# Every second probability eviction moves to ScalarE, one scaling moves to VectorE, and a drain loop starts two heads earlier

### What is the reference?

```python
# per core: x (2048, 1024), 16 heads of 64, window of 512 keys
q, k, v = split(x @ W_qkv + b_qkv)
q, k = layernorm(q), layernorm(k)              # over each head's 64
scores = q @ k.T / 8, masked to 0 <= row - col < 512
x1 = layernorm(x + softmax(scores) @ v @ W_out + b_out)
n = x1 * rsqrt(mean(x1**2) + 1e-6)
s = 127 / clip(max(abs(n)), 1e-5)
out = layernorm(x1 + (round(n * s) / s) @ (w_int8 * weight_scale).T + bias)
```

### What was edited?

Three things. In `stage_transpose`, the eviction of an odd unit (odd head) is a ScalarE copy followed by a ScalarE fence, in place of a VectorE copy. In the attention loop the thunks are drawn from head 0 on, not from head 2 on. In `t6`, `x * scale + 256.5` is one VectorE tensor_scalar, in place of a ScalarE activation that VectorE waited for; its constant column in `cst` goes.

```diff
@@ stage_transpose
             dst = probsT[u % 4].ap()[:, 0:w]
-            W("vector", "sPE", vPE_av_u.get(u - 4, 0))
-            vDV_pt_u[u] = ("sDV", pt_evac(dst, w, vPE))
+            if u % 2 == 1:
+                W("scalar", "sPE", vPE_av_u.get(u - 4, 0))
+                W("scalar", "sPE", vPE)
+                INC("scalar", "sAC", lambda e, dst=dst, w=w: e.activation(
+                    out=dst, in_=ptb[:, 0:w], func=AF.Copy))
+                v = FAC()
+                G["ptev"] = ("sAC", v)
+                vDV_pt_u[u] = ("sAC", v)
+            else:
+                W("vector", "sPE", vPE_av_u.get(u - 4, 0))
+                vDV_pt_u[u] = ("sDV", pt_evac(dst, w, vPE))
             expPEgate[u + 4] = vPE
@@ attn_half
-                if h >= 2:
-                    drain_chain(1)
+                drain_chain(1)
@@ t6
-                W("scalar", "sDV", vDV_fsc[p])
-                W("scalar", "sDV", G["sqf"])
-                G["ryact"] = INC("scalar", "sAC", lambda e: e.activation(
-                    out=ry.ap(), in_=x1b[p % 2].ap(), func=AF.Identity,
-                    scale=L[:, 10:11], bias=cst.ap()[:, 2:3]))
-                W("vector", "sAC", G["ryact"])
+                OP("vector", lambda e: e.tensor_scalar(
+                    out=ry.ap(), in0=x1b[p % 2].ap(), scalar1=L[:, 10:11],
+                    scalar2=256.5, op0=ALU.mult, op1=ALU.add))
                 OP("vector", lambda e: e.tensor_copy(
                     out=rci.ap(), in_=ry.ap()))
```

More of the change, by code:

```diff
@@ L148, in build_nc @@
         wss = sb("wss", [1, 1], F32)
-        cst = sb("cst", [128, 3], F32)
+        cst = sb("cst", [128, 2], F32)
         fence = sb("fence", [128, 2], F32)
@@ L225, in build_nc @@
         OP("vector", lambda e: e.memset(cst.ap()[:, 0:1], 1e-5))
-        OP("vector", lambda e: e.memset(cst.ap()[:, 2:3], 256.5))
         OP("vector", lambda e: e.memset(cst.ap()[:, 1:2], 1e-6))
```

### What does the profiler show before the change?

The page is one execution under the profiler, slowest core; times in us unless marked ns, Lnnn a source line. Parts: engine busy times, 40 slices in busy tenths (PEclk is TensorE's granted clock), DMA queues, the critical chain, the costliest instruction groups (busy, mean ns, idle before and its releaser), DMA issues.

```text
span 1845.4 us, 20937 instructions; the slowest of 8 cores (1842.1 to 1845.4 us)
## 1 busy us (share of the span) xinstructions
PE 853.8 (46%) x5096; PEld 428.0 (23%) x5096; DVE 987.8 (54%) x1986; ACT 424.6 (23%) x865; POOL 344.6 (19%) x281
## 2 busy tenths in 40 slices
PE   0135555363454546455454544545455354545521
PEld 0011222121222222122322322222222222332300
DVE  2126554736547473654737456473645737465455
ACT  0001221313132131322312232230322213233211
POOL 0000111112222121221302122130222212232200
PEclk9997666576565756657575665757566575656665
DMA  9420000000101001010000101000010000000000
GB/s 155 94 69 6 1 7 6 12 6 1 29 1 29 1 1 29 1 29 1 25 5 1 29 1 29 1 24 6 1 29 1 23 1 1 24 24 1 24 12 23
DMA packets 11806, 35.09 MB, mean 19 GB/s; under 512 B 1322, under 2 KB 1450, under 8 KB 11690
## 3 DMA queue, kind: packets, MB, share of 16 engines
q0 software_dynamic: 4480, 12.59, 4.4%
q1 hardware_dynamic: 7210, 21.17, 3.3%
HBM read 37.97 MB, written 8.39 MB: 25 GB/s over the span
## 4 chain that ended last, share of the span: by engine, by line
DVE 47%; PE 25%; issue 11%; ACT 7%; DMA 3%; DVEq 2%; POOL 2%; another core or an unknown queue 2%; ACTq 0%; POOLq 0%; SPq 0%
PE big L332 8%; PE big L824 5%; DVE probsT L196 4%; PE ptp L186 3%; PE big L854 3%; ACT probs L445 3%; DMA rci<-w 2%; DVE fence L172 2%; PE avp L477 2%; DVE negC L438 2%; DVE zzb L350 2%; DVE lar L549 2%; DVE arena L360 2%; DVEq L48 2%; DVE arena L352 2%
## 5 line engine op out<-in xcount | busy, mean ns | idle before, releaser
L451 POOL TENSOR_TENSOR probs<-probs,mask4s 128x640 bf16<-128x640 bf16 (+4 forms) x256 | 331.7, 1296 | 1240.6 <-ACT probs L445 1230.9
L186 PE MATMUL ptp<-idents,probs 128*128 128x128 bf16 x1120 | 159.8, 301 | 448.7 <-DVE probsT L196 269.4
L332 PE MATMUL big<-wqkvb,xfm 128*128 128x512 bf16 x768 | 231.2, 469 | 56.1 <-DVE vtm L718 33.0
L186 PEld LDWEIGHTS ptp<-idents,probs 128*128 128x128 bf16 x1120 | 100.1, 129 | 535.6 <-issue 535.1
L196 DVE COPY probsT<-ptp 128x640 bf16<-128x640 bf16 (+4 forms) x256 | 115.2, 450 | 88.0 <-PE ptp L186 64.2
L824 PE MATMUL big<-woutb,afm 128*128 128x512 bf16 x256 | 88.1, 506 | 120.7 <-DVE afm L196 120.7
L477 PE MATMUL avp<-vtm,probsT 128*128 128x65 bf16 x1120 | 106.5, 241 | 64.2 <-ACT araw L490 30.3
L445 ACT ACTIVATE probs<-scp,negC 128x640 bf16<-128x640 f32 (+4 forms) x128 | 93.1, 727 | 179.3 <-DVE fence L172 159.2
L332 PEld LDWEIGHTS big<-wqkvb,xfm 128*128 128x128 bf16 x768 | 86.5, 117 | 189.2 <-issue 142.9
L445 ACT ACTIVATE probs<-big,negC 128x640 bf16<-128x640 f32 (+4 forms) x128 | 93.1, 728 | 99.5 <-DVE fence L172 86.6
L357 ACT ACTIVATE sqqk<-zzb 128x1024 bf16<-128x1024 bf16 x32 | 33.8, 1056 | 343.0 <-DVE zzb L350 343.0
(11 more groups left out here) (120 smaller groups left out, 1245.3 us busy)
## 6 DMA issues: line engine op xcount, KB each, us to landing
xres<-x SPq DMA_DIRECT2D x16, 512.0 KB, 4.3
out<-x1b SPq DMA_DIRECT2D x16, 512.0 KB, 2.9
wqkvb<-wqkv POOLq DMA_DIRECT2D x1, 6144.0 KB, 43.5
rci<-w SPq DMA_DIRECT2D x16, 256.0 KB, 2.6
xbf<-x POOLq DMA_DIRECT2D x16, 256.0 KB, 3.9
woutb<-wout POOLq DMA_DIRECT2D x1, 2048.0 KB, 55.2
mask4s<-mask SPq DMA_DIRECT2D x1, 160.0 KB
idents<-ident SPq DMA_DIRECT2D x1, 32.0 KB
```

What stands on the lines that cost most here:

```text
L186: fn = lambda e, src=src, c=c: e.transpose(ptb[:, c * 128:(c + 1) * 128], src, ident.ap())
L332: OP("tensor", lambda e, l=lhs, r=rhs, ps=ps, kk=kk: e.matmul(ps, l, r, start=(kk == 0), stop=False))
L451: e.tensor_mul(pb[:, 0:w], pb[:, 0:w], mask4.ap()[:, moff:moff + w]))
```

### How long did it take before?

| | |
|---|---|
| time before, median of 3 | 1848.66 us (1847.27 to 1848.87) |
| profiled execution, its time and its span | 1847.11 us, 1845.4 us |
| VectorE (DVE) busy | 987.8 us, 54% |
| TensorE (PE) busy | 853.8 us, 46% |
| ScalarE (ACT) busy | 424.6 us, 23% |
| GpSimd (POOL) busy | 344.6 us, 19% |
| chain that ended last | DVE 47%, PE 25%, issue 11%, ACT 7% |
| granted TensorE clock, mean | 0.665 |

### What was predicted before the run?

VectorE was taken to bound heads with thunks, the loop of TensorE and evictions the bare last heads. Terms of -1.3 - 2.3 + 1.2 - 1.1 + 3.3 gave -0.2 us a round, taken as -8 us in all: 1840 us, between 1815 and 1865.

### Did it help?

The changed kernel takes 1884.75 us (median, 1883.55 to 1892.04) beside 1848.73 us for the kernel before, a ratio of 1.02, 95% interval 1.0186 to 1.0213: 2% slower, where 1840 us was forecast, between 1815 and 1865. The profiled execution has a span of 1882.3 us at a mean granted clock of 0.661.

The account below looks back on a forecast made before the run.

Parts of the forecast that it names:

- scaling on VectorE: In t6: VectorE works about 0.81 us plus 0.1 of gap where it sat idle 2.23 us, saving 1.3 us a round.
- thunks drawn two heads earlier: Heads 0 and 1: filled VectorE idle wins some 2.3 us a round; five bare heads instead of three give back 1.2.
- ScalarE evictions beside thunks: Odd evictions in heads with thunks: three save 1.8 us, the fourth costs 0.7, net 1.1 us less a round.
- ScalarE evictions in bare heads: Last heads: evictions end some 1.5 us later than on VectorE, costing about 3.3 us a round in stalls and tail.
- The main mechanism: On ScalarE an eviction waits behind the exponential of two heads on; thunks hide this, bare heads cannot: about 3.3 us.
- three stalls of 0.85 us: Bare heads: TensorE has only a product and scores as filler, so 0.85 us of stall at each of three odd heads.
- The part behind the last head: Tail of a round's attention: 0.9 us more from late ScalarE evictions.
- the fourth: The odd eviction on ScalarE ahead of the square that t4 waits for: it costs 0.7 us a round.
- the carrying over to the whole kernel: Shorter evictions in four narrow rounds, only the t6 saving in last rounds: mean -0.5 us over 16 rounds, -8 us.
- The strongest way to the other side: ScalarE evictions also stall heads with short thunks, and bare heads by over 1.2 us each: 2 us a round more, 1872 us.
- Slower: Whole kernel: the outcome of a longer time than before, given a chance of 0.33.

### Why was the prediction wrong?

The change makes the kernel 36 us slower because four of the eight evictions a round that it gives to ScalarE stand in heads without a thunk (a piece of layer norm or quantisation issued with a head), called bare heads here, where nothing covers their latency. With those four (units, that is heads, 9, 11, 13 and 15) back on VectorE and the rest of the change kept, the kernel takes 1826.7 us in place of 1884.75: they cost 58 us, more than the whole loss, and the rest of the change gains 22.

The prediction was a sum of four terms a round, -0.2 us in all for a full-width round: it took three savings of 3.5 us and one cost of 3.3 us to cancel. The savings came to 1.8 us and the cost to 4.2. Each term can be measured from the stretches of a round (both loops of eight heads together, us, mean of ten rounds; before 76.4 us, changed kernel 78.7):

| term | predicted | measured | by which kernels |
|---|---|---|---|
| scaling on VectorE | -1.3 | -0.3 | the kernel before with it alone: 76.1 |
| thunks drawn two heads earlier | -1.1 | -1.2 | the kernel before with it alone: 75.2 |
| ScalarE evictions beside thunks | -1.1 | -0.4 | the changed kernel without ScalarE evictions 75.0, with those of units 1 to 7 alone 74.6 |
| ScalarE evictions in bare heads | +3.3 | +4.2 | from 74.6 to the changed kernel's 78.7 |
| sum | -0.2 | +2.4 | 78.7 - 76.4, before rounding |

Point by point:

- The main mechanism was named and given its sign: behind the exponential two heads on, an eviction ends late, and bare heads cannot hide it. The size was too small: 4.2 us a round in place of 3.3. It was priced as three stalls of 0.85 us and 0.9 us behind the last head, which add up to 3.45 and not to the 3.3 that was used. The trace shows a pair of units at 4.50 us where the same heads take 3.34 with VectorE evictions and 3.35 in the kernel before, about 1.15 us a stall. The part behind the last head was right: from the transposes of unit 15 to the reciprocal the mean grew from 4.76 to 5.52 us. The way from the end of the transposes to the start of the next is 2.23 us in place of 0.86, and 1.09 of it passes until the ScalarE copy starts, behind the exponential. With the fence behind the copy (0.20 us) taken away, a pair took 4.21 us and the kernel 1875.4, so the latency of this loop does set the pace.
- The thunks drawn two heads earlier did what was said: the kernel before with this alone takes 1836.8 us. That two thunks, 8.6 us of VectorE's busy time, move from the second loop of heads to the first costs nothing: the first grows by 6.8 us and the second shrinks by 7.9.
- The scaling on VectorE failed by the most, 0.3 us saved in place of 1.3. "1.3 us less" priced the new operation rightly (0.75 us) but took the operations behind it as they were. The removed idle time had kept the cast away from a GpSimd mask product. With the scaling alone changed, the cast takes 1.70 us in place of 0.69 and the kernel 1849.0 us, the same as before. In the changed kernel it is the subtraction behind the cast that is caught, 2.23 us in place of 1.23. The Trainium skill, in "SBUF — State Buffer", section "Who interferes with whom", says that VectorE and GpSimd contend for a shared port pair when VectorE runs a cast or tensor_scalar in a 2-port mode or an operation with two SBUF inputs, and that a tensor_reduce never contends on this chip. The traces agree: the cast goes from 0.69 to 1.70 us, a two-input tensor_tensor from 1.23 to 2.23, while all 48 row sums `lar<-ry` of the changed kernel with VectorE evictions lie between 1.219 and 1.221 us, although 39 of them run beside a mask product.
- The evictions beside thunks gain 0.4 us and not 1.1. VectorE is rid of four copies of 0.6 us with their gaps, but t4, the thunk that waits for a square on ScalarE, takes back 1.4 us of that (27.6 us of idle time over 16 rounds without ScalarE evictions, 50.5 with those of units 1 to 7). That leaves 1.0 us, near the 1.1 forecast, which had counted three savings and 0.7 us of cost for the fourth. Most of the rest went into a tiny two-input operation on `lar` that now meets mask products (0.4 us a round) and into longer waits of the row maximum for its scores (0.2 us).
- The last step that failed, and a small one, was the carrying over to the whole kernel. I took the narrow rounds for cheaper and the last rounds for a gain, and so made -0.5 of -0.2. The four narrow rounds, from the third cast of q to the seventh, took 10.4 us longer in the changed kernel, 2.6 each, and the two attention rounds without qkv matmuls 3.4 and 3.8 us longer.
- The round that was called typical ahead of the prediction, 89 us long, was not a whole one: a round is about 109 us from one cast of q to the next. None of the terms hung on it.
- The strongest way to the other side, 2 us a round more than forecast by larger stalls, came near the size (1872 us beside 1884.75), partly by luck: a bare stall measured about 1.15 us and not over 1.2, the heads with thunks lost nothing clear, and the scaling's missing 1.0 us, which it did not name, made up the rest. Slower deserved more than 0.33: every gain rested on VectorE idle time or copies taken away, each of which the next wait could take back, while the cost lay in plain sight on the path of the bare heads.

Moving the evictions alone onto the kernel before takes 1919.5 us, worse by 71 us, where all eight cost 56 us within the change. There the scaling of t6 (the thunk that scales for the rounding), still on ScalarE, also queues behind an eviction, and the cast waits 3.91 us in place of 2.23. So in the change the VectorE scaling probably saves part of what the evictions would otherwise cost, although alone it is worth nothing. That is argued from this wait: no run has the evictions and the scaling without the earlier thunks.

### What carries over to other kernels?

Before an eviction moves to a less busy engine, look at what stands ahead of it in that engine's program order and at the loop it closes: with one transpose buffer, 1.4 us of latency cost about 1.15 us wherever TensorE had nothing else to do. Beside thunks the same move neither cost nor clearly gained (1826.7 us in place of 1828.3). Share such work out by stage, not by parity. And treat an idle gap on VectorE beside a busy GpSimd with care: it may be what keeps the next operations clear of it.

### What did the runs show of the hardware?

A cast from f32 to int16 over 1024 elements took 0.69 us clear of GpSimd and 1.70 us when it began 0.35 us into a mask product of 1.50 us: its excess, 1.01 us, is near the 1.15 us that the product still had to run. What starts first goes undisturbed: in the changed kernel the 13 casts that began 0.03 to 0.53 us before a mask product took 0.69 us, and the one that began 0.11 us into one took 1.83. A tiny two-input operation on one column, 0.16 us clear of GpSimd, took 0.48 us (9 times) or 0.66 us (11 times) of its 32 times in the changed kernel, beside mask products. In both the wait shows as duration, not as idle time. Evicting 640 bf16 columns from PSUM took 0.70 us on ScalarE and 0.49 on VectorE.
